# A third K job computed whole before the first maxima, with the last rows of x loaded and measured earlier

### What does this kernel compute?

```python
def reference(x, ctx, tau, delta, Wq, bq, Wk, bk, Wv, bv, Wo, bo, Wg, W1, b1, W2, b2):
    q = split_heads(layernorm(x) @ Wq.T + bq)      # 2048 rows, 16 heads of 16
    k = split_heads(ctx @ Wk.T + bk)               # 1601 rows
    v = split_heads(ctx @ Wv.T + bv)
    scores = (einsum('bhqd,bhkd->bhqk', q, k) * tau + delta) / sqrt(16)
    x = x + merge_heads(softmax(scores) @ v) @ Wo.T + bo
    n = layernorm(x)
    G, I = top_k(softmax(n @ Wg.T).T, 128)         # per expert: 128 rows and their gates
    y = zeros_like(x)
    for e in range(8):
        h = gelu_tanh(n[I[e]] @ W1[e] + b1[e])
        y[I[e]] += G[e][:, None] * (h @ W2[e] + b2[e])
    return x + y
```

### Which lines change?

Job 3 has 1024 columns, in two banks of 512. Its second bank goes from the list of pieces to a place ahead of the first maximum, so that 24 pieces are left of 26, and a piece follows three maxima of every four in place of four of every five. The load of x rows 1536 to 2047 (512 KB) is issued right behind that of rows 1024 to 1535, and not behind the stores of K. The statistics of these rows (four bn_stats, four bn_aggr on VectorE) are taken before the first maximum and not behind the third.

```diff
@@ sync
             load_x(2)
+            load_x(3)
...
             store_job(0)
             store_job(1)
-            load_x(3)
             for part, made in enumerate((part_hi, part_mid, part_lo)):
                 near_q(1, part, made, 3, q_loaded[1])
@@ tensor
             assert use[0] == PRO_USES
-            job_bank(3, 0)
-
-
-            pieces = [(job_part, 3, 1, c) for c in range(NC)]
+            for k in range(2):
+                job_bank(3, k)
+
+
+            pieces = []
...
             for k in range(P1_USES):
                 maxima(0, 0, k, ring(PRO_USES, PRO_PARITY, k), columns=False)
-                if k % 5 != 4 and pieces:
+                if k % 4 != 3 and pieces:
                     piece(*pieces.pop(0))
@@ vector
             assert use[0] == PRO_USES
+            statistics(3)
...
             for k in range(P1_USES):
                 maximum(k, ring(PRO_USES, PRO_PARITY, k))
-                if k == 2:
-                    statistics(3)
```

### Where does the old version spend its time?

The page is one execution under the profiler, slowest core; times in us unless marked ns, Lnnn a source line. Parts: engine busy times, 40 slices in busy tenths (PEclk is TensorE's granted clock), DMA queues, the critical chain, the costliest instruction groups (busy, mean ns, idle before and its releaser), DMA issues.

```text
span 774.6 us, 23566 instructions
## 1 busy us (share of the span) xinstructions
PE 742.6 (96%) x10277; PEld 396.7 (51%) x10277; DVE 616.8 (80%) x903; ACT 515.5 (67%) x987; POOL 92.2 (12%) x114
## 2 busy tenths in 40 slices
PE   8798999999999999999999999999999989889996
PEld 5444344444444444444554444445544423778995
DVE  5899999899988899999889998998898800777530
ACT  3555777878776778778677878786779897301231
POOL 5557200000001000000000000001000000301552
PEclk9999999999999999999999999999999999899999
DMA  6675643000001000000010000000000002980221
GB/s 235 156 178 146 156 146 96 23 3 22 3 22 56 23 3 23 4 21 20 5 56 22 16 9 23 3 22 29 31 2 3 2 2 90 378 292 22 35 35 21
DMA packets 34029, 47.17 MB, mean 61 GB/s; under 512 B 4185, under 2 KB 28274, under 8 KB 33514
## 3 DMA queue, kind: packets, MB, share of 16 engines
q1 hardware_dynamic: 30682, 40.86, 17.1%
q0 software_dynamic: 1872, 2.76, 2.2%
q10 hardware_dynamic: 1376, 2.10, 0.8%
HBM read 33.58 MB, written 9.93 MB: 56 GB/s over the span
## 4 chain that ended last, share of the span: by engine, by line
PE 84%; DVE 5%; ACT 3%; DMA 2%; issue 2%; POOL 2%; ACTq 1%; SPq 0%; DVEq 0%; POOLq 0%
PE psum L1138 44%; PE psum L1232 23%; PE psum L1383 4%; PE psum L1398 4%; PE psum L1184 2%; DVE mx L1507 2%; ACT p_ring L955 2%; PE psum L1061 2%; PE psum L1171 1%; DMA wslot<-in_ctxT 1%; PE psum L1044 1%; PE psum L1157 1%; PE psum L1177 1%; PE psum L1341 1%; DMA q_st<-p_ring 1%
## 5 line engine op out<-in xcount | busy, mean ns | idle before, releaser
L1507 DVE TENSOR_REDUCE mx<-psum 128x1 f32<-128x802 f32 (+1 forms) x512 | 486.2, 987 | 45.3 <-PE psum L1138 31.7
L955 ACT ACTIVATE p_ring<-psum 128x512 f32<-128x512 f32 x832 | 441.3, 602 | 115.4 <-PE psum L1138 111.6
L1138 PE MATMUL psum<-q_st,k_st 101*32 101x512 bf16 x3328 | 281.1, 381 | 7.1 <-ACT p_ring L955 5.6
L1138 PE MATMUL psum<-k_st,q_st 99*32 99x400 bf16 (+1 forms) x3816 | 250.1, 335 | 0.4
L1232 PE MATMUL psum<-p_ring,v_sb 128*32 128x512 f32 x1664 | 215.1, 592 | 0.0
L1138 PEld LDWEIGHTS psum<-k_st,q_st 99*32 99x32 bf16 x3816 | 98.0, 96 | 147.6 <-DVE mx L1507 52.9
L1138 PEld LDWEIGHTS psum<-q_st,k_st 101*32 101x32 bf16 x3328 | 90.1, 96 | 120.7 <-ACT p_ring L955 63.7
L1021 ACT ACTIVATE hT<-psum,b_sb 128x128 f32<-128x128 f32 x64 | 17.5, 381 | 78.7 <-PE psum L1383 78.7
L1232 PEld LDWEIGHTS psum<-p_ring,v_sb 128*32 128x32 f32 x1664 | 51.0, 110 | 27.9 <-ACT p_ring L955 1.1
L769 POOL TENSOR_TENSOR ve<-mv,eps_sb 128x2 f32<-128x2 f32 x6 | 1.2, 196 | 447.8 <-DVE mv L1556 447.8
L1044 PE MATMUL psum<-ident 128*128 128x128 f32 x226 | 34.5, 310 | 2.4 <-POOL ident L653 1.9
(11 more groups left out here) (177 smaller groups left out, 528.8 us busy)
## 6 DMA issues: line engine op xcount, KB each, us to landing
k_st<-in_w SPq DMA_DIRECT2D x6, 1024.0 KB, 10.8
q_st<-qparts SPq DMA_DIRECT2D x84, 64.0 KB, 2.4
wslot<-in_w SPq DMA_DIRECT2D x4, 1024.0 KB, 10.0
k_st<-kparts SPq DMA_DIRECT2D x18, 208.0 KB, 4.6
qparts<-p_ring SPq DMA_DIRECT2D x6, 384.0 KB, 4.2
x_res<-in_x SPq DMA_DIRECT2D x4, 512.0 KB, 5.2
out_x<-x_res SPq DMA_DIRECT2D x4, 512.0 KB, 3.0
xn_rows<-xn SPq DMA_DIRECT2D x4, 512.0 KB, 3.9
```

Source lines behind the costliest of these rows:

```text
L955: act.activation(p_ring[:, p_place(g, s), hh, :], st[:, ST_PLACE[n], :], ACT.Exp).then_inc(exp_done, 1)
L1138: ins = pe.matmul(place[lo:lo + HSLOT, :], weights[:, lo:lo + HSLOT], moving, start=True, stop=True)
L1507: dve.tensor_reduce(mx[:, t * HG + hh, half:half + 1], w[:, :, 0:HALF[half][1]], AX.XY, ALU.max) \
```

### How fast was the old version?

| | us |
|---|---|
| median of 3 runs | 777.61 (775.72 to 778.56) |
| the profiled execution | 776.38 |
| its span | 774.6 |
| TensorE busy | 742.6 (96%) |
| VectorE busy | 616.8 (80%) |
| ScalarE busy | 515.5 (67%) |
| GpSimd busy | 92.2 (12%) |

### Did it help?

The kernel now needs 0.71% less time.

| | before | after |
|---|---|---|
| median | 778.16 us (775.72 to 779.49, 6 runs) | 772.25 us (771.87 to 773.67, 6 runs) |
| the profiled execution | 776.38 us | 772.49 us |
| its span | 774.6 us | 770.8 us |
| TensorE busy | 742.6 us | 742.7 us |

The ratio is 0.9929, with a 95% interval of 0.9909 to 0.9949: 4.0 to 7.1 us less, 5.5 us at the middle. The two profiled executions differ by 3.8 us of span, less than the 5.9 us between the medians.

What follows compares the result with a forecast made beforehand. VectorE was taken to pace the first 32 maxima; statistics 1.85 us, pieces 1.0 us and an earlier start up to 0.5 us made 2.9 to 3.4 us. About 3.3 us off 777.61 gave 774.3 us, range 771.8 to 777.0.

Steps and rivals of the forecast that it cites:

- The statistics: Between the first 32 maxima on VectorE: moved into its 2.30 us idle time ahead of them, they save 1.85 us.
- size of about 3.3 us: Whole kernel: the predicted gain out of 777.61 us, after also passing the chain of the last jobs.
- the sum of 2.9 to 3.4 us: Stretch of the first 32 maxima: total saving predicted from three things taken off VectorE's path.
- VectorE sets the pace: First 32 maxima, 29.80 to 63.94 us: VectorE's reductions of about 0.95 us are 30.4 of the 34.1 us.
- Job 3 and the rhythm of the pieces: Among the first maxima: two fewer large pieces and three per four maxima save 1.0 of VectorE's 1.9 us other waits.
- The start up to 0.5 us sooner: Ahead of the first maximum: the 512 KB load no longer runs beside the queries, so maxima may start up to 0.5 us sooner.
- The way to a slower kernel: Early 512 KB load competes with K's first parts; first maximum some 5 us later, about 779.7 us; slower by over 0.5%: 0.06.

### Why was the prediction right, and where it was not?

The main cause: the end of the opening is set by the projection jobs that TensorE does in pieces between the maxima, and the change releases the second to last of them, job 7, 3.6 us earlier (its eviction from PSUM by ScalarE moved from 58.43 to 54.82 us). GpSimd's and ScalarE's splitting of jobs 7 and 8 and the last store follow in one chain of 18.8 us that did not change, the exponential that waits for this store moved from 77.25 to 73.67 us, and the rest of the kernel was only shifted. The medians fell by 1.2 to 2.3 us more than that. A likely cause is that the change closes two gaps of TensorE behind which its clock falls in some executions; this is inferred, as the point on the clock says.

- **The direction was right, and the size of about 3.3 us came near, in part by luck.** The traces show 3.6 us at the last wait of the opening and 3.8 us of span; the fastest executions are 3.85 us apart (775.72 and 771.87 us). But the sum of 2.9 to 3.4 us was made for the maxima on VectorE, which ended only 2.6 us sooner. The medians lie 5.9 us apart in the six executions of each that the result rests on, and 4.8 us in a second set. So 772.25 us was inside the range of 771.8 to 777.0 us, near its lower edge, and the outcome was faster by over 0.5%, to which the prediction gave 0.36 against 0.58 for a change within 0.5%.
- **"VectorE sets the pace" named the wrong chain for the end.** The prediction made its sum on VectorE's reductions, and let the exponentials that wait for the last jobs move along with the maxima. They moved with the jobs. With job 3 whole in front, the statistics left between the maxima and TensorE kept busy behind them, VectorE's maxima ended 0.4 us sooner after the first maximum, job 7 was evicted 1.4 us sooner and the exponential behind the last store came 1.3 us sooner. With the whole change and job 7's last piece two maxima later, VectorE's maxima ended 0.5 us later, job 7 and that exponential were 2.1 us later, and the time rose from 772.95 to 775.78 us by the median and by 1.5 us by the fastest. What was right in it: up to job 7's last piece VectorE is on this chain too, with 10.2 of the 25.5 us from the first maximum in the kernel after.
- **The statistics were sized right,** at 1.85 us of the path: with them and their load moved, and TensorE kept busy ahead of the first maximum, job 7 came 1.95 us sooner after the first maximum (27.23 against 29.18 us). They count because TensorE, with two buffers for its maxima, stalls for 2.33 us behind them, and its pieces stand still with it.
- **Job 3 and the rhythm of the pieces were undersized,** at 1.0 us. On the way to job 7's eviction they are worth 1.75 us on top of the statistics and 1.4 us alone. The estimate counted VectorE's short waits, and there they gave less, 0.7 us on top and 0.4 us alone; what moves is job 7's last piece, which has two large pieces less ahead of it and stands one maximum earlier.
- **The start up to 0.5 us sooner did not come.** The last query parts landed at 29.20 us against 29.12, with the 512 KB load gone from beside them. The load was not what held them.
- **The way to a slower kernel did not occur.** It was that the early load would hold up the first parts of K. The load was issued at 11.45 us together with the one before it, the first maximum started at 29.34 against 29.25 us, and the statistics ran at 27.34 us without a wait.
- **No term of the sum was for the clock.** The kernel before left TensorE without work for 2.70 us ahead of the first maximum and for 2.33 us behind the statistics; the change shortens the first to 1.14 us and takes away the second. Of the kernel before:

```profile
29.25 0.50 PE L1157 MATMUL psum<-k_st,q_st 99*128 99x401 bf16 x2 [2.70 <-DMA q_st<-p_ring]
...
36.10 0.52 PE L1157 MATMUL psum<-k_st,q_st 99*128 99x400 bf16 x2 [2.33 <-DVE mx L1507]
```

With the first gap left in, a profiled execution had 2.23 us of idle time and then a granted clock of 0.50 over 30 to 32 us, where matmuls took twice as long (1.2 GHz); with the second left in, another had 2.27 us and then 0.50 over 38 to 40 us. The Trainium skill, "TensorE: Matmul & The Clock Gate", section "Part 1: The HAM clock gate (the 'warmup' mystery)", says that a gate passes half or all of the clock's pulses by how busy TensorE has been; these traces agree, with 0.50 behind those gaps and 1.00 around them. Ten idle matmuls in the first gap brought that kernel from 775.41 to 774.03 us, and its highest execution from 779.23 to 774.62; nine in the second brought the other from 776.17 to 774.91 us. Measured against the kernel before on the same chip, each filling returned about 1 us of the median, and this is not clear of the noise.

These gaps are not the only place where the clock falls. In the search for the experts' rows, late in the kernel, it was lower in both profiled executions, before and after (stretch, its length, busy time and instructions of TensorE, granted clock, share of the DMA engines, GB/s):

```profile
672.00:676.00 4.00, 4.00 (x32) 0.50 1.06 369
```

```profile
668.00:672.00 4.00, 4.00 (x32) 0.50 1.05 369
```

The search took 27.65 and 27.64 us, against 26.85 and 26.83 us in two of the other kernels whose clock stayed at 1.00 there: 0.8 us lost in either, which their difference does not show. In two of the experiments' traces the clock was 0.50 over 10 to 12 us, and the projections made there ended about 1 us late.

The spread goes with the clock. Of the 38 executions of the kernel before in the experiments, the twelve with a mean granted clock of 0.990 or less took 777.69 to 781.42 us (median 779.4), and the ten with 0.994 or more 775.79 to 778.07 us (median 777.0); none of the ten executions of the kernel after was under 0.992. But no execution of the kernel before was traced with a fall behind its two gaps. How much of its spread, and of the 1.2 to 2.3 us by which the medians fell beyond the traces, comes from these gaps is inferred from the kernels that keep one of them, and from what filling them returned; it is not shown.

### What carries over to other kernels?

Where an engine alternates between two streams, as TensorE here with maxima for VectorE and pieces for ScalarE, follow both to the place where they next meet: the busier reader is not always the one that ends last, and the position of the last piece in the order can be worth more than the reader's load. Work that must be done somewhere is well placed in a gap of TensorE, as it takes away the gap as well as the time elsewhere; if there is none to put there, idle matmuls may do, and here they returned about 1 us. Look at the spread of the executions and at the mean clock of each, and not at the median alone: a kernel that has full clock in the stretch that you changed and a range of 4 us may be losing it in executions that were not traced, or in another stretch. And where an execution starts late, compare distances from a common mark, not positions.

### What did the runs show of the hardware?

A gap of 2.2 to 2.3 us in TensorE's work stood ahead of a fall of its clock to the lower level in three traces: the granted clock was 0.62 over 30 to 34 us behind 2.23 us, 0.74 over 38 to 44 us behind 2.27 us, and 0.57 over 78 to 82 us behind 2.25 us. The kernel before has gaps of 2.70 and 2.33 us in its trace, and stayed at 1.00 behind both. So a gap of this length does not decide it by itself. Nor does a fall need one: in the search for the experts' rows, with small matmuls and idle times of 0.52 and 0.85 us ahead, the clock fell in six of the eight traces, those of the kernels before and after among them, and stayed at 1.00 in two with the same idle times.

A tiny operation of VectorE waited for GpSimd. The subtraction of 16 elements behind the maxima takes 0.164 us in most slots, but in the kernel before, with the last reduction done and GpSimd 0.16 us into a subtraction of 1024 elements, it was:

```profile
64.10 2.13 POOL L680 TENSOR_TENSOR p_ring<-p_ring 128x1024 bf16<-128x1024 f32 x1 [1.17 <-ACT p_ring L886]
64.26 2.00 DVE L1519 TENSOR_TENSOR m_parts<-negm,m_parts 128x16 bf16<-128x16 f32 x1
```

It ended at 66.26 us, when GpSimd had ended at 66.23. In the kernel after, it took 0.98 us and ended at 62.65 with GpSimd at 62.61; with the whole change and job 7's last piece two maxima later, it ran at 62.20 us, ahead of GpSimd's subtraction at 62.63, and took 0.17. The Trainium skill, "SBUF — State Buffer", section "SBUF: two separate sides", says that VectorE with two inputs from SBUF and GpSimd lock one pair of ports for whole instructions; the three durations agree. So job 7's chain probably reaches the first slot by this way too: the slot's first matmul moved by 3.45 us, from 70.86 to 67.41 us, though the maxima ended only 2.6 us sooner. Its effect on the time was not tried by itself; the later wait for the store would hide it.
